# A four-layer MetaFormer on one core: VectorE's operations in another order, and two loads swapped

### Which function is being tuned?

```python
x = x + L0_conv(_ln_c(x))              # projections, causal 4-tap filter, gate
t = t + L0_ffn(_ln_t(t))               # 8 experts, 2 per token
x = x + L1_conv(_ln_c(x), rhs)         # 3x3 convolution, quantised to integers
t = t + L1_ffn(_ln_t(t))               # 8 experts, 2 per image
x = x + L2_conv(_ln_c(x))              # squeeze and excite
t = t + L2_ffn(_ln_t(t), edge_index)   # attention over 262144 edges routes 4 experts
x = x + L3_conv(_ln_c(x), h)           # wavelet along three axes
t = t + L3_ffn(_ln_t(t))               # 8 experts, 2 per token
```

### Which lines change?

```diff
-FAR_FIRST = FAR_STEPS - 2 * BLOCKS
+FAR_FIRST = FAR_STEPS - 2 * (BLOCKS - 1)
...
-            sp.dma_start(dn3[:].rearrange("p a c -> p (a c)"), a["dn3"]).then_inc(dn3_in, 16)
             for n in range(2, PIECES):
                 load_piece(n)
+            sp.dma_start(dn3[:].rearrange("p a c -> p (a c)"), a["dn3"]).then_inc(dn3_in, 16)
...
             def sort_list(g, e):
-                r = 3 * g + e
-                if e < 3 and r < BLOCKS:
+                r = e if g == 0 else 8 + 2 * (g - 1) + e
+                if (g == 0 or e < 2) and r < BLOCKS:
...
             layer_norm(X, 1e-6)
-            v.wait_ge(w0_in, 80)
-            v.wait_ge(pool_const, POOL_CONSTS)
-            v.wait_ge(weights_cut, 1)
-            turn_groups(T_L0C, group_norm)
             v.wait_ge(edges_in, 32)
             far_part = esrc.bitcast(F32)
             st(v.tensor_scalar(keys[:].bitcast(I32), edst, W - 1, None, ALU.bitwise_and))
...
             st(v.scalar_tensor_tensor(keys[:], keys[:], 1.0, isnear, ALU.add, ALU.mult))
+            v.wait_ge(w0_in, 80)
+            v.wait_ge(pool_const, POOL_CONSTS)
+            v.wait_ge(weights_cut, 1)
+            turn_groups(T_L0C, group_norm)
             st(v.tensor_scalar(far_part, edst, 1.0, 1.0 / FAR_KEY, ALU.add, ALU.mult))
...
                 st.leave(NG // 2)
+            far_digits(kept, NSEG * KEPT)
             with v.Fori(0, NG // 2) as it:
                 st.enter(it, 4)
                 for half in range(2):
...
             ask("pool", v.tensor_copy(over[:, 1:3], lists[:, LIST_ROUNDS - 1, :, BLK - 1]))
-            far_digits(kept, NSEG * KEPT)
             answer("pool")
...
                 add_block(b)
-                for n in range(2):
+                for n in range(2 if b + 1 < BLOCKS else 0):
                     count_far(FAR_FIRST + 2 * b + n)
```

### What does the profiler show before the change?

How to read it: one execution, slowest core, us unless ns; L and a number is a source line. 1 busy time by engine, 2 the same in 40 slices (tenths; PEclk the granted TensorE clock), 3 DMA queues, 4 the chain that set the end, 5 groups by cost and what they waited for, 6 DMA issues and landing times.

```text
span 1228.5 us, 16166 instructions
## 1 busy us (share of the span) xinstructions
PE 732.0 (60%) x4919; PEld 431.5 (35%) x4919; DVE 909.5 (74%) x1779; ACT 424.7 (35%) x780; POOL 374.2 (30%) x391
## 2 busy tenths in 40 slices
PE   0333589889443470048999887500122289999992
PEld 0133123223132140036666655300021256666661
DVE  3988888888768668979999888696898934444444
ACT  1413344444222221242666544012122034444440
POOL 4100300000200001027777777200000067777751
PEclk9755799999655675557999998855655589999996
DMA  8000000000000000011222221085001011111112
GB/s 209 1 0 1 1 1 1 1 1 1 0 1 0 1 1 32 4 29 28 64 75 62 61 45 18 5 267 130 0 0 35 1 22 25 26 25 26 26 22 109
DMA packets 25402, 41.61 MB, mean 34 GB/s; under 512 B 10219, under 2 KB 14443, under 8 KB 24299
## 3 DMA queue, kind: packets, MB, share of 16 engines
q1 hardware_dynamic: 12395, 29.12, 8.3%
q0 software_dynamic: 10624, 7.30, 4.2%
q10 hardware_dynamic: 2304, 4.20, 0.9%
HBM read 31.17 MB, written 9.42 MB: 33 GB/s over the span
## 4 chain that ended last, share of the span: by engine, by line
DVE 37%; PE 26%; POOL 16%; issue 14%; ACT 3%; DMA 3%; DVEq 1%; POOLq 0%; SPq 0%; ACTq 0%; PEldq 0%
POOL hS L2195 15%; PE ps L1778 9%; PE ps L1790 5%; DVE dn L729 3%; DVE seg L731 2%; DVE hS L776 2%; PE ps L1799 2%; DVE ACC L1406 2%; DVE lnvar L626 2%; DVE XC L623 2%; DVE lnsum L620 1%; DMA keys<-in_up 1%; PE ps L1959 1%; DVE hS L998 1%; PE ps L1871 1%
## 5 line engine op out<-in xcount | busy, mean ns | idle before, releaser
L2195 POOL DMA_INDIRECT hS<-src_rows,dn x176 | 181.3, 1030 | 58.7 <-issue 53.3
L2218 POOL DMA_INDIRECT hS<-x_rows,fetch x78 | 75.8, 972 | 230.0 <-DVE fetch L864 206.6
L1778 PE MATMUL ps<-xt,arena 128*128 128x256 f16 x936 | 129.9, 279 | 0.9 <-ACT xt L1514 0.7
L2042 PE MATMUL ps<-arena 128*128 128x320 f32 x352 | 109.7, 469 | 27.5 <-DVE arena L1250 27.5
L920 DVE SCALAR_TENSOR_TENSOR hS<-ps,sil 128x512 f32<-128x512 f32 x117 | 77.2, 685 | 59.6 <-ACT sil L1520 59.6
L1520 ACT ACTIVATE sil<-ps 128x512 f32<-128x512 f32 x117 | 69.9, 597 | 120.8 <-PE ps L1778 120.8
L1483 ACT ACTIVATE hS<-ps,ub 128x512 f32<-128x512 f32 x128 | 80.2, 683 | 55.0 <-PE ps L1831 54.9
L1778 PEld LDWEIGHTS ps<-xt,arena 128*128 x936 | 87.0, 98 | 32.9 <-issue 17.7
L2225 POOL DMA_INDIRECT y_rows<-hS,fetch x78 | 77.0, 988 | 47.3 <-DVE hS L927 35.1
L2042 PEld LDWEIGHTS ps<-arena 128*128 128x128 f32 x352 | 70.5, 205 | 59.1 <-issue 34.3
L1668 PE MATMUL ps<-identh,yg 128*128 128x128 f16 x160 | 22.5, 291 | 108.2 <-DVE yg L669 92.2
(11 more groups left out here) (438 smaller groups left out, 1527.7 us busy)
## 6 DMA issues: line engine op xcount, KB each, us to landing
arena<-place_rows SPq DMA_DIRECT2D x22, 256.0 KB, 3.4
unit_out<-sil ACTq DMA_DIRECT2D x16, 256.0 KB
hS<-src_rows,dn POOLq DMA_INDIRECT x176, 2.9
ACC<-in_up SPq DMA_DIRECT2D x6, 457.5 KB, 6.3
keys<-in_up SPq DMA_DIRECT2D x6, 457.5 KB, 8.3
hS<-unit_out SPq DMA_DIRECT2D x1, 2048.0 KB, 13.1
dn<-in_dn SPq DMA_DIRECT2D x1, 1536.0 KB, 21.6
hS<-x_rows,fetch POOLq DMA_INDIRECT x78, 2.4
```

What stands on the lines that cost most here:

```text
L1778: ins = t.matmul(ps[2 * w + n % 2][:, c * SLOT:(c + 1) * SLOT], up3[:, part, bass.ds(expert[0] * PER_E + (w * UP3H + at), P)], xt3[:, i % ...
L2042: ins = t.matmul(ps[6 + b % BANDS][:, 0:BAND * MSG], onehot[:, b % 2, c], spread[:, b % 2, c].rearrange("p w m -> p (w m)"), start=False, ...
L2195: q.indirect_dma_start(gsrc[:, b % GATHERS, c], None, src_rows, bass.IndirectOffsetOnAxis(ap=nodes[:, at:at + 1].bitcast(U32), axis=0)).th ...
L2218: q.indirect_dma_start(got3[:, i % AHEAD, j], None, x_rows, bass.IndirectOffsetOnAxis(ap=fetch[:, 0, at:at + 1].bitcast(U32), axis=0)).the ...
```

### What were the times without the change?

| what | value |
|---|---|
| time, median of 3 (lowest, highest) | 1234.06 us (1233.39, 1238.07) |
| the profiled execution, time and span | 1230.44 us, 1228.5 us |
| busy: DVE, PE, ACT, POOL | 909.5 us (74%), 732.0 (60%), 424.7 (35%), 374.2 (30%) |
| chain that ended last: DVE, PE, POOL, issue | 37%, 26%, 16%, 14% |
| input x has landed, DVE starts | 5.85 us |
| first and last of the five key operations (L958, L962), start; the next one (L963) | 40.30, 47.38; 49.71 us |
| wait for GpSimd's cut of the first weights ends | 28.43 us |
| last up-projections (L1778): count, busy | 936, 129.9 us |
| moved in the first slice of 30.7 us, in the 27th (799 to 829 us) | 209 GB/s, 267 GB/s |
| the last wait on that stretch of the chain: transfer of a piece into `keys` | 821.43 to 839.45 us |
| a piece, two halves; dn3 | 457.5 KB each transfer; 1536 KB |

### Faster or slower?

The edit saved 1.2% of the run time.

The changed kernel takes 1219.39 us, median of 6 runs (1217.86 to 1222.05), against 1233.74 us for the kernel before beside it; the ratio is 0.9876, 95% interval 0.9853 to 0.9899. It is 1.2% faster, some 14 to 15 us. The profiled execution took 1218.36 us, its span is 1216.1 us against 1228.5. VectorE is busy 914.5 us against 909.5, GpSimd 382.8 against 374.2: the same instructions, and both engines take longer over them.

What follows compares the result with a forecast made beforehand. VectorE was taken to bound every place the change touches except two waits on other work; terms of -9, -6, -2.8, -1 and -5 were summed to about -23 from 1234, so 1211 us, range 1205 to 1222.

Steps and rivals of the forecast that it cites:

- the sort rounds: VectorE's 9.1 us wait for the first fold: five more rounds at 1.21 us fit, later groups carry two: -6 us.
- the loads: Without dn3's 1.57 MB ahead, third and fourth pieces land about 5.9 us sooner, inside the wait for ScalarE's cut: -5 us.
- the key operations: First weights: five VectorE operations, 9.4 us, moved into the 14.2 us wait for GpSimd's weight cut, ending near 27: about -9.
- the far digits: Removed from beside GpSimd's reduction: about -2.8 us; ahead of the taps their 3.8 us hide in VectorE's wait.
- the -9: Gain in us from key operations at the first weights; lost if GpSimd's constants slow down beside them, leaving 1220.
- the other terms: Sort rounds -6, far digits about -2.8, far steps in the edge stage's tail -1, loads -5 us.
- The far steps: Two leave the edge stage's tail behind the last block: -1 us; ahead of the first block 2.5 us vanish behind gathers.
- The forecast's way to a slower kernel: TensorE's clock falls in a third of the last experts' stage, adding 43 us: 1254; chance of slower 0.02.

### Why the prediction's sum was too large, and its range held

The forecast was about 23 us less (its terms add up to 23.8), 1211, with 1205 to 1222 as the range; 14 us less came, 1219.4. Between the two profiles the sort rounds gave 5.6 us, the loads 3.9, the key operations 2.7 and the far digits 1.1; the gathers took 2.1 longer.

**Main cause of the shortfall: the five key operations brought 2.7 us of the 9 forecast.** The step that failed is "the five should end near 27, just inside the gap: about -9", the gap being VectorE's wait of 14.2 us for GpSimd's cut of the first weights. They did end there, at 26.53 us, but by two errors that cancelled: the edges were there by 14.4 us and not at 16 to 18, and the five took 12.1 us instead of 9.4. And the gap didn't stay where it was. GpSimd spends it making constants and cutting the first weights, and beside VectorE's key operations GpSimd's instructions stood still until VectorE's had ended: a pair of `affine_select` went from 2.33 to 4.97 us, a cast from 1.04 to 2.97, and VectorE's first operation behind the wait started at 35.19 instead of 28.43. So 9.4 us were hidden and 6.8 put back. With this move alone the kernel took 0.9979 of its time before, 2.6 us less. With the 24 constants that this first operation doesn't need made behind the weights' cut, it started at 24.20 in the changed kernel, which then took 1210.8 us.

The prediction had named just this ("if GpSimd's constants slow down beside VectorE's key operations, the -9 goes and 1220 is left"), but left it out of its sum; the rows could not tell, since in the kernel before VectorE ran nothing beside these constants from 14.2 us on. That 1219.4 came so near to 1220 is in part luck: the -9 did not go whole, and the other terms, 14.8 us together, came to 9.7. The Trainium skill's "SBUF — State Buffer", section "Who interferes with whom", says of the ports that the two engines share that the second one "fully blocks". The trace agrees, in an `affine_select` of 0.24 us that took 1.39 and ended 0.10 us behind VectorE's operation.

**The sort rounds held.** Forecast -6 for five more sort rounds in VectorE's wait for the first fold of layer 1's experts; between matched instructions the stretch is 5.6 us shorter, and that wait fell from 9.1 to 3.1 us. VectorE did set the pace there, as forecast. No run moved these rounds alone, but the stretch takes 87.8 and 89.1 us in the two profiles with the old order and 82.2 to 84.0 in the four with the new one.

**The far digits: the removal held, what it uncovered was missed.** The far digits are five VectorE operations, 3.8 us. Ahead of the taps of layer 1's 3x3 convolution, their new place, they cost nothing: from TensorE's first tap product to the layer norm behind the taps it is 17.12 us, before 17.13, while VectorE's waits for the taps fell from 8.6 to 4.4 us. In their old place, beside GpSimd's reduction, 3.2 us went, where 2.8 were forecast. But GpSimd then adds a bias, and this addition came 6.8 to 7.0 us behind the reduction in the three kernels without the digits there, though VectorE had asked for it sooner. In the changed kernel it fell on the centring of a layer norm, 6.53 us in place of 2.36, and 2.1 us were lost again. With the digits alone put back that pair took 2.36 us and the stretch was only 1.05 us longer.

**The loads: right in kind, mis-sized.** With the 1.57 MB of `dn3` behind the pieces of layer 3's weights and not ahead of them, the third and fourth piece were to land 5.9 us sooner, for a gain of 5. The third piece came 3.9 us sooner, and the stretch gained 3.9. No run put this load back alone, but from the read-out of the edge sums to the cut of the fourth piece the two profiles with the old order take 47.55 and 48.25 us, the four with the new one 43.6 to 44.2. The term that was mis-sized is the rate: 267 GB/s was the mean of a slice of 30.7 us. Between 815 and 830 us, just ahead of the third piece, the transfers of the kernel before moved 326 to 459 GB/s, and 1.57 MB in 3.9 us would be some 400.

**The far steps: no gain in the tail, and no price in front.** Forecast was -1 for two counting steps taken from behind the last block of the edge stage. They had not held up the read-out behind them: it starts 3.5 to 3.7 us after the block's last product in the three profiles with the steps there and 3.5 to 3.9 in the three without. The 0.9 us by which the tail is shorter in the changed kernel is scatter of the block's products, as the tail is 16.94 us with the far digits put back and the same steps, against 16.96 in the kernel before. The gathers of that stage took 2.1 us longer from first to last; with the far steps put back they took as long (236.2 us), so it isn't these steps. What does decide it stays open: the changed kernel and the two with its digits or its far steps put back lie at 235.9 to 236.3 us, the one with only the key operations moved and the one with the constants moved at 234.6, the kernel before at 233.7.

Another 0.8 us lie in the first experts' stage, which the change doesn't touch. From its `gate` operation to the layer norm behind it the six profiles of this study take 196.5 to 198.6 us (before 197.9, changed 197.2), so these 0.8 us are scatter. The forecast's way to a slower kernel did not come: the up-projections of the last experts were busy for 129.7 us, before 129.9.

The sum: key operations -2.7, first experts -0.8, sort rounds -5.6, far digits -3.2 and +2.1, up to the first gather +0.1, gathers +2.1, tail of the edge stage -0.9, loads -3.9 and the rest +0.3 make, but for rounding, the 12.4 us between the two profiled spans; the medians differ by 14, as the profiled execution of the kernel before was 3.3 us below its median and that of the changed kernel 1.0 below.

### What carries over to other kernels?

Before work is moved into an engine's wait, ask what the awaited engine does in that time, and whether the two can run side by side: here VectorE's wait for GpSimd was not free time for VectorE operations that read two SBUF tensors (2.29 us on 128 x 2048 elements) or for a `tensor_scalar` that runs at about double their rate (1.23 us). It is better to shorten the awaited work first (here by making only what the wait needs ahead of it). And when operations go from one place to another, look also one stage on at what they had kept apart.

### What did the runs show of the hardware that was not expected?

- VectorE and GpSimd held each other up in both directions, and by whole instructions: a key operation of 2.29 us took 3.06 beside GpSimd's `affine_select`, and VectorE's small `tensor_scalar` on 128 x 32 took 2.22 us instead of 0.18 behind a GpSimd addition that was running, while a `tensor_reduce` of 2.29 us beside the same addition took 2.29. A GpSimd memset, which reads no tensor, and a VectorE operation with two inputs did run together: with the constants moved the memset took its usual 0.95 us inside a key operation.
- A gather that GpSimd issues can be held up as well. Timeline of the kernel before, a gather that starts inside VectorE's product of two SBUF tensors (two of 1.45 us, merged): it takes 1.64 us instead of 0.94. Of the 18 gathers over 1.2 us in that trace 17 started inside such a product; 27 others started inside one and took less.

```profile
577.42 0.94 POOL L2195 DMA_INDIRECT hS<-src_rows,dn  x1 [0.30 <-issue]
...
578.00 2.89 DVE L1250 TENSOR_TENSOR arena<-hS 128x1280 f32<-128x1280 f32 x2
...
578.67 1.64 POOL L2195 DMA_INDIRECT hS<-src_rows,dn  x1 [0.30 <-issue]
```

- In the three kernels in which VectorE asked sooner, 6.8 to 7.0 us passed from GpSimd's reduction across partitions to its next instruction (7.03 us in the changed kernel, marked as issue); what fills them the traces don't show.
